# A transformer layer on one core: the next row's layer norm in the FFN's PSUM bank, an earlier load of a row's first FFN tile, and later FFN input transposes

### What does this kernel compute?

```python
x = L0_attn_x                                      # (8, 1024, 256)
x = x + attn(layernorm(x), W_in, b_in, W_out, b_out)
x = x + ffn(layernorm(x), w_gate, w_up, w_down)

# attn: proj = x @ W_in.T + b_in; q, k = rope(q), rope(k)
#       att = softmax(q k^T / 8 + causal mask); y = att v; y @ W_out.T + b_out
def fp4_linear(x, w):
    return fp4_quant_dequant(x) @ fp4_quant_dequant(w).T
# ffn:  h = silu(fp4_linear(x, w_gate)) * fp4_linear(x, w_up)
#       fp4_linear(h, w_down)
```

### What was edited?

The constants move slots. `XT_SLOT`, where an FFN tile's input is transposed, goes from slot 3 to 4 of the tile, and the first two of the four gate and up matmuls (`GU_SLOT`) go from 4 and 6 to 5 and 7. The next row's layer norm has its statistics in slots 8 to 11, its normalising in 9 to 12 and its transposes in 14 to 17, and uses bank 7 of PSUM, the FFN's, instead of bank 6; waits order it behind the FFN's last gate and up matmuls and the FFN's (or, in the first row, the FFN weights') next use of the bank behind it. On SyncE both halves of the layer norm's input are loaded before the first placement of queries and keys, both halves of the tables before the second, and the load of the next row's first FFN tile stands before the last placement instead of behind two later stores.

```diff
@@ -99,7 +99,7 @@
 PT_SLOT = [8, 0, 4, 0]
 
 
-XT_SLOT, GU_SLOT, HT_SLOT, DN_SLOT = 3, (4, 6, 8, 10), (15, 16), 17
+XT_SLOT, GU_SLOT, HT_SLOT, DN_SLOT = 4, (5, 7, 8, 10), (15, 16), 17
 FFN0 = (3, 19)
 FFN0_TAIL = (0, 1, 2, 3)
 TAIL_SLOTS = DN_SLOT + 4
@@ -140,21 +140,20 @@
 
 
 LN_CHUNKS = NT // 2
-LN_STAT, LN_NORM = (7, 9, 13, 15), (8, 10, 14, 16)
-LN_SLOT = (10, 12, 17, 18)
+LN_STAT, LN_NORM = (8, 9, 10, 11), (9, 10, 11, 12)
+LN_SLOT = (14, 15, 16, 17)
 BIAS_SLOT = (10, 12, 14, 16)
 PROJ_SLOT = (25, 29, 33, SLOTS)
 
 
 BANK6 = {}
-for _last in (False, True):
-    _users = [(PV_SLOT + 4 * k, 0, "pv", k) for k in range(NBLOCK)]
-    _users += [(at, 1, "v", k) for k, at in enumerate(V_SLOT)]
-    _users += [(at, 2, "ln", k) for k, at in enumerate(LN_SLOT) if _last]
-    _users += [(at, 3, "proj", k) for k, at in enumerate(PROJ_SLOT)]
-    _users.sort()
-    for _before, _user in zip([(0, 0, None, 0)] + _users, _users):
-        BANK6[(_last, *_user[2:])] = _before[2:]
+_users = [(PV_SLOT + 4 * k, 0, "pv", k) for k in range(NBLOCK)]
+_users += [(at, 1, "v", k) for k, at in enumerate(V_SLOT)]
+_users += [(at, 2, "proj", k) for k, at in enumerate(PROJ_SLOT)]
+_users.sort()
+for _before, _user in zip([(0, 0, None, 0)] + _users, _users):
+    BANK6[_user[2:]] = _before[2:]
+
 
 
 def seq_program(nc, x, win, wout, bqk, bv, bout, wg, wu, wd, cos, sin, ident, maskb, out):
@@ -463,13 +462,11 @@
 
         def bank6_free(eng, s, kind, k):
 
-            before, at = BANK6[(s.last, kind, k)]
+            before, at = BANK6[(kind, k)]
             if before == "pv":
                 eng.wait_ge(y_lo, NBLOCK * s.n + at + 1)
             elif before == "v":
                 eng.wait_ge(v_ok, 4 * s.n + at + 1)
-            elif before == "ln":
-                eng.wait_ge(ln_lo, LN_CHUNKS * (s.b + 1) + at + 1)
             elif before == "proj":
                 eng.wait_ge(proj_add, 4 * (s.n + 1) + at + 1)
             else:
@@ -581,33 +578,26 @@
 
             def one(s, following):
                 if s.last:
-                    sp.wait_ge(rope_mul, 4 * s.qkv(1) + 2)
-                    settle(sp)
-                    for k in range(2):
-                        ln_load((s.b + 1) % B, k)
+                    for half in range(2):
+                        sp.wait_ge(rope_mul, 4 * s.qkv(1) + 2 * half + 2)
+                        settle(sp)
+                        for k in (2 * half, 2 * half + 1):
+                            ln_load((s.b + 1) % B, k)
                 place(s.qkv(1), 1, 0)
-                if s.last:
-                    sp.wait_ge(rope_mul, 4 * s.qkv(1) + 4)
-                    settle(sp)
-                    for k in range(2, LN_CHUNKS):
-                        ln_load((s.b + 1) % B, k)
                 sp.wait_ge(qk_mm, 4 * s.qkv(1) + 4)
                 settle(sp)
                 w_in_load(0, (s.g + 1) % G)
                 if s.last:
-                    sp.wait_ge(ln_tr, LN_CHUNKS * (s.b + 1) + 2)
-                    settle(sp)
-                    table_load(0)
+                    for half in range(2):
+                        sp.wait_ge(ln_tr, LN_CHUNKS * (s.b + 1) + 2 * half + 2)
+                        settle(sp)
+                        table_load(half)
                 place(s.qkv(1), 1, 1)
                 if s.weights:
                     fw_start(2 * s.g + 1)
                 sp.wait_ge(v_mm, 4 * s.n + 4)
                 settle(sp)
                 w_v_load((s.g + 1) % G)
-                if s.last:
-                    sp.wait_ge(ln_tr, LN_CHUNKS * (s.b + 2))
-                    settle(sp)
-                    table_load(1)
                 place(s.qkv(0), 0, 0)
                 sp.wait_ge(qk_mm, 4 * s.qkv(0) + 4)
                 settle(sp)
@@ -618,13 +608,13 @@
                         ffn_load(s.b - 1, 2 * s.g + 2, 0)
                 if s.last:
                     mid_store(s, 0)
+                    sp.wait_ge(mid_out[0], 16 * (s.b + 1))
+                    settle(sp)
+                    ffn_load(s.b, 0, 0)
                 place(s.qkv(0), 0, 1)
                 if s.last:
                     for c in (1, 2):
                         mid_store(s, c)
-                    sp.wait_ge(mid_out[0], 16 * (s.b + 1))
-                    settle(sp)
-                    ffn_load(s.b, 0, 0)
                 if s.ffn:
                     ffn_store(s.b - 1, 2 * s.g + 1, 1, s.nf)
                     if not s.last:
@@ -720,8 +710,14 @@
                 if slot in V_SLOT:
                     v_piece(s, V_SLOT.index(slot))
                 if s.last and slot in LN_SLOT:
-                    bank6_free(pe, s, "ln", LN_SLOT.index(slot))
-                    ln_piece(s.b + 1, LN_SLOT.index(slot), filler)
+                    k = LN_SLOT.index(slot)
+                    if k > 0:
+                        pe.wait_ge(ln_lo, LN_CHUNKS * (s.b + 1) + k)
+                    elif s.ffn:
+                        pe.wait_ge(signals[0].up, 2 * (s.nf + 1))
+                    else:
+                        pe.wait_ge(fw_lo, FW_ROUND[2 * s.g + 1])
+                    ln_piece(s.b + 1, k, ps[:, 7, :])
 
             def proj(s, slot):
                 if slot in PROJ_SLOT:
@@ -843,6 +839,8 @@
                     if r < FW_ROUND[u + 1]:
                         if at == 0:
                             pe.wait_ge(fw_q, u + 1)
+                            if s.last and m == 1:
+                                pe.wait_ge(ln_lo, LN_CHUNKS * (s.b + 2))
                         if r > 0:
                             pe.wait_ge(fw_lo, r)
                         for j in range(4 if at == 0 else 2):
@@ -853,6 +851,8 @@
                 if s.weights:
                     fw(s, slot)
                 if s.ffn:
+                    if s.last and slot == FFN0[0] + HT_SLOT[0]:
+                        pe.wait_ge(ln_lo, LN_CHUNKS * (s.b + 2))
                     for m in range(2):
                         ffn_piece(streams[m], s.nf, slot - FFN0[m])
 
@@ -899,7 +899,7 @@
                 if slot in V_SLOT:
                     v_part(s, V_SLOT.index(slot))
                 if s.last and slot in LN_SLOT:
-                    ln_part(s.b + 1, LN_SLOT.index(slot), filler)
+                    ln_part(s.b + 1, LN_SLOT.index(slot), ps[:, 7, :])
 
             def exp(s, u):
                 if u >= UNITS:
```

### What does the profiler show before the change?

How to read it: one execution, slowest core, us unless ns; L and a number is a source line. 1 busy time by engine, 2 the same in 40 slices (tenths; PEclk the granted TensorE clock), 3 DMA queues, 4 the chain that set the end, 5 groups by cost and what they waited for, 6 DMA issues and landing times.

```text
span 3765.6 us, 75847 instructions
## 1 busy us (share of the span) xinstructions
PE 3138.7 (83%) x21873; PEld 2564.2 (68%) x21873; DVE 2501.9 (66%) x5144; ACT 1932.2 (51%) x4757; POOL 1757.2 (47%) x1951
## 2 busy tenths in 40 slices
PE   4888888888888788888888888888788888888865
PEld 3766677766777667776677767777677766777654
DVE  5666666776766666776666766666666675766667
ACT  3555555554555455555455545555455544555431
POOL 4444455444445545445345544445345444445531
PEclk8999999999999999999999999999999999999987
DMA  7333333233333343233333333233333333333320
GB/s 241 94 95 104 106 99 80 79 105 91 88 85 92 84 113 81 78 88 96 91 91 86 86 92 97 77 86 105 87 88 88 84 94 90 84 85 92 86 68 17
DMA packets 226648, 345.69 MB, mean 92 GB/s; under 512 B 56720, under 2 KB 101776, under 8 KB 226320
## 3 DMA queue, kind: packets, MB, share of 16 engines
q1 hardware_dynamic: 226320, 342.07, 33.4%
HBM read 112.21 MB, written 25.17 MB: 36 GB/s over the span
## 4 chain that ended last, share of the span: by engine, by line
PE 51%; DVE 20%; issue 11%; SPq 7%; ACT 6%; DMA 2%; POOL 2%; DVEq 1%; ACTq 0%; POOLq 0%
PE ps L788 12%; PE ps L669 8%; PE ps L671 7%; PE ps L670 7%; PE ps L771 7%; PE ps L755 4%; PE ps L756 4%; DVE nmax L1097 3%; ACT arena L938 3%; DVE rot L1063 2%; SPq L521 2%; SPq L522 2%; SPq L520 2%; DVE h L1026 2%; DVE h L1027 2%
## 5 line engine op out<-in xcount | busy, mean ns | idle before, releaser
L1281 POOL TENSOR_SCALAR arena<-arena,rinv 128x128 f32<-128x128 f32 (+7 forms) x1029 | 806.1, 783 | 1768.2 <-DVE rinv L1105 1767.5
L915 ACT ACTIVATE arena<-ps,nmax 128x128 f32<-128x128 f32 (+7 forms) x1029 | 765.6, 744 | 1268.3 <-DVE nmax L1097 1266.9
L1097 DVE TENSOR_REDUCE nmax<-ps 128x1 f32<-128x128 f32 (+7 forms) x1029 | 767.5, 746 | 545.7 <-PE ps L758 520.3
L771 PE MATMUL ps<-identf,arena 128*128 128x128 f32 x4612 | 731.4, 284 | 310.6 <-POOL arena L1281 158.8
L771 PEld LDWEIGHTS ps<-identf,arena 128*128 128x128 f32 x4612 | 498.1, 142 | 421.1 <-ACT arena L938 202.6
L938 ACT COPY arena<-ps 128x512 f32<-128x512 f32 (+3 forms) x1539 | 692.7, 483 | 107.3 <-PE ps L788 87.6
L788 PE MATMUL ps<-arena,v 128*64 128x256 f32 (+1 forms) x5120 | 562.7, 366 | 42.8 <-DVE xT L1054 31.3
L755 PE MATMUL ps<-kh,qs 128*128 128x384 f32 (+5 forms) x1541 | 563.0, 367 | 30.4 <-DMA kl<-rot 20.7
L756 PE MATMUL ps<-kl,qs 128*128 128x384 f32 (+5 forms) x1541 | 529.7, 345 | 0.0
L788 PEld LDWEIGHTS ps<-arena,v 128*64 128x64 f32 x5120 | 353.8, 138 | 207.5 <-issue 49.2
L1267 POOL TENSOR_TENSOR rot<-rot 128x512 f32<-128x512 f32 x262 | 338.4, 1292 | 51.3 <-DVE rot L1063 51.3
(11 more groups left out here) (222 smaller groups left out, 5943.5 us busy)
## 6 DMA issues: line engine op xcount, KB each, us to landing
qs<-rot SPq DMA_DIRECT2D x1040, 64.0 KB, 2.0
kh<-rot SPq DMA_DIRECT2D x1040, 64.0 KB, 2.0
kl<-rot SPq DMA_DIRECT2D x1040, 64.0 KB, 2.0
w_in<-win_split SPq DMA_DIRECT2D x65, 512.0 KB, 3.7
w_v<-wv_split SPq DMA_DIRECT2D x33, 512.0 KB, 3.3
w_out<-wout_split SPq DMA_DIRECT2D x33, 512.0 KB, 3.9
resid<-in_x SPq DMA_DIRECT2D x9, 1024.0 KB, 6.1
mid<-resid SPq DMA_DIRECT2D x32, 256.0 KB, 2.3
```

The source lines that it names most:

```text
L771: mm = pe.transpose(ps[:, 4 + tg % 2, j * P:(j + 1) * P], prob(u, (j0 + j) * P, P), identf[:, :])
L915: act.activation(prob(u, 0, w).rearrange("p (c k) -> p c k", k=chunk), src, ACT.Exp, bias=nmax[:, u % STATS:u % STATS + 1], scale=1.0, acc ...
L1097: dve.tensor_reduce(nmax[:, u % STATS:u % STATS + 1], ps[:, b0:b0 + w // chunk, 0:chunk], axis=AX.XY, op=ALU.max, negate=True).then_inc(ma ...
L1281: pool.tensor_scalar(pr, pr, rinv[:, u % STATS:u % STATS + 1], 1.0, ALU.mult, ALU.mult).then_inc(prob_ok, 1)
```

### How long did it take before?

| | |
|---|---|
| median of 3 runs | 3769.02 us (3760.46 to 3769.07) |
| the profiled execution's own time | 3767.48 us |
| its span in the trace | 3765.6 us |
| TensorE matmuls busy | 3138.7 us (83%) |
| VectorE busy | 2501.9 us (66%) |
| ScalarE busy | 1932.2 us (51%) |
| GpSimd busy | 1757.2 us (47%) |
| mean granted TensorE clock | 0.956 of full speed |
| chain that ended last: TensorE | 51% of the span |
| chain that ended last: VectorE | 20% of the span |

### What happened to the run time?

Run time went down by 3.4%.

The changed kernel took 3637.11 us, the median of 4 runs (3634.36 to 3641.14), against 3768.36 us before (median of 4 runs, 3760.46 to 3769.07): 0.9657 of the time, 95% interval 0.964 to 0.9674.

A forecast was written before the change was run, and what follows sets the result against it. The prediction took TensorE to set the pace and its idle time to be what can be won. It summed 3769 - 44 - 25 - 3 + 27 = 3724 us, with a range of 3675 to 3775 us.

The forecast's parts named there:

- TensorE sets the pace: Where the change acts: TensorE is busy for 83% of the span; most of VectorE's idle time is waiting for scores.
- The wait for the quantised input vanishes a slot later: TensorE's wait at the FFN input transposes, 124.2 us in 58 waits, should nearly vanish with the transposes one slot later.
- Only 40% of it, 44 of 110 us, is gained: FFN input transposes: 44 us saved of 110 us of waits, as the time may partly reappear elsewhere on TensorE.
- the wait would move to the probabilities: Reason for the discount at the FFN input transposes: time may reappear where TensorE waits for probabilities; no separate size.
- The early load is worth 3 us, since TensorE has hardly a wait there: First FFN tile's load: removes 28.8 us of VectorE's waits but hardly any of TensorE's, so 3 us saved.
- The layer norm in the other bank is worth 25 us: Layer norm leaving the bank shared by values and attention outputs: half of 50 us of TensorE waits saved, 25 us.
- The delayed placement costs 27 us: Last group's second placement, behind both table loads: 5 us lost in each of 8 rows, 40 us at most, 27 taken.

### Why was the prediction wrong?

The direction was right, the size was not: 45 us were forecast and 131 us came. The main cause of the measured time is that the FFN's input transposes, a slot later than before, no longer stop TensorE for work that VectorE finishes at the end of the slot before. With the slots of the transposes and of the first two gate and up matmuls alone changed, the kernel before took 0.974 of its time (98 us less), and with them alone put back the changed kernel took 1.0026. The second cause is the early load of a row's first FFN tile, without which the changed kernel took 0.9816 instead of 0.9657 (60 us). The layer norm's bank and slots and SyncE's other order together cost about 28 us by the ratios (0.974 with the slots alone, 0.9816 with everything but the early load).

- *TensorE sets the pace.* Right. In an ordinary step of 105 us it was busy 92.92 us before and 92.96 of 102 us after, with the same work on all engines.
- *The wait for the quantised input vanishes a slot later.* Right: 124.2 us in 58 waits became 21.8 in 2, and VectorE's wait for ScalarE's copy of the same transposes, 58.2 us in 56, which the prediction didn't name, fell to 1.3 us in 4.
- *Only 40% of it, 44 of 110 us, is gained.* This step failed. The slots alone gave about 98 us. The reason given, that the wait would move to the probabilities, was half true: that wait rose from 158.8 to 202.4 us with the slots alone changed, 43.6 us of the 102.9 that went. What the sum put at nothing is matmul time: the same matmuls took 45.7 us less there (some of it the difference between the two comparisons), at a mean granted clock of 0.966 instead of 0.956. Moving the gate and up matmuls without the transposes made the kernel 0.5% slower (1.0029 to 1.0071), so the gain isn't theirs alone; the transposes alone were not run.
- *The early load is worth 3 us, since TensorE has hardly a wait there.* This step failed most. It is worth 50 to 60 us in the changed kernel; in the kernel before it was not measured by itself. Without it VectorE waited 2.6 to 6.5 us for the tile at each of the 8 row ends (39.1 us), because the load stood behind 24 placement transfers that take SyncE 16 us, and the maximum of the next scores stands behind this wait; TensorE then shows the time as a wait for GpSimd's normalised probabilities, which is why it was overlooked: without the early load that line was 188.7 us, with it 161.8. In all, TensorE's idle time grew by 28.1 us and its matmul time by 22.3 us (3124.5 against 3102.2), at a clock of 0.957 against 0.962. How much of the second follows from the first stays open.
- *The layer norm in the other bank is worth 25 us.* Not isolated, and nothing like it was seen. Its two waits, 50.0 us, went and 19.6 us came. But with the slots alone the ratio is 0.974, and with the bank and SyncE's order added (all but the early load) it is 0.9816: together they cost 0.8%, some 28 us, in comparisons on different chips. The delayed placement accounts for 0.5% of it, and what is left is within the intervals. So no gain from the bank was shown.
- *The delayed placement costs 27 us.* Mechanism right, size near: VectorE waited 27.6 us more for placed keys than before, 9.2 us of it in the first row and 0 to 4.7 us in each other, and with the placement between the table loads the kernel was 0.5% faster, about 19 us. In the first row the wait was longest: the rotation waited 9.19 us, TensorE 8.0 us for the probabilities behind it, and the step grew by 10.8 us. The placement explains 5.5 us of these; where the other 5.3 us come from was not isolated.

The first row's last step shows what such a wait does, here in the changed kernel, VectorE's timeline and the table of stretches:

```profile
430.49 0.75 DVE L1063 SCALAR_TENSOR_TENSOR rot<-ps,bqk_t,sin_t 128x512 f32<-128x512 f32 x1 [9.19 <-DMA kl<-rot]
```

```profile
425.00:430.00 5.00, 0.39 (x6) 0.14 (x2) 0.00 (x0) 0.00 (x0) 0.00 (x0) 1.00 0.43 105
430.00:435.00 5.00, 1.62 (x7) 1.57 (x7) 4.47 (x7) 1.15 (x3) 1.82 (x2) 0.52 0.53 184
435.00:440.00 5.00, 2.80 (x12) 2.08 (x10) 4.96 (x10) 2.08 (x5) 2.31 (x3) 0.50 0.38 92
```

For 5 us the other engines do nothing and TensorE is busy for 0.39 us, and after it TensorE runs at a granted clock of 0.50 to 0.52, near the lower of its two levels, 1.2 GHz, for the next 10 us. The Trainium skill puts it so in "TensorE: Matmul & The Clock Gate", Part 1: the clock isn't boosted by activity, it is throttled without it. This trace agrees, with 0.52 behind a stretch in which TensorE was busy for 0.39 of 5 us.

### What carries over to other kernels?

When the engine that sets the pace waits at every repetition for work that another engine finishes in the slot before, take the whole wait (here 1.8 us, 56 times) as one case of what a slot of distance gives, beside the discounted one. Here 98 us came from 103 us of waits. That the two agree so well is partly luck: 44 us of the waits did move elsewhere, and faster matmuls made up for them. A wait of a supporting engine has to be followed to what stands behind it in that engine's own order: waits of VectorE of 2.6 to 6.5 us for a small load were worth 6 to 7 us a row, though TensorE had no wait for that load. And where one queue issues everything, ask of each reordering what the 24 transfers (16 us) in front of or behind a load now delay. Putting one placement between two loads made the changed kernel 0.5% faster; that together with half of the layer norm's inputs behind another placement made it 1.2% slower.

### What was not expected of the hardware?

TensorE's busy time isn't a fixed sum of work: the same 21873 matmuls took 3138.7 us before, 3136.0 us with only the slots put back, 3093.0 us with only the slots changed, and 3102.2 us with the whole change, at mean granted clocks of 0.956, 0.954, 0.966 and 0.962. On one chip the 17 executions of the kernel before had clocks of 0.956 to 0.961, those with the slots alone changed 0.964 to 0.966, and those with the gate and up matmuls alone moved 0.942 to 0.951, so these three differ by more than the executions of one kernel do. The 36.5 us between the kernel before and the changed one are spread over the rows with FFN tiles: 17.0 us in their first steps, 13.6 us in the second and third, 8.2 us in the last, and 3.4 us the other way in the first row's last step. Which idle spell decides it was not isolated.
